# One block for the heads and the MLP: the first batch's MLP rows prepared during the last batch, its products between the last three heads

**Profiler page.** The page is one execution under the profiler, slowest core; times in us unless marked ns, Lnnn a source line. Parts: engine busy times, 40 slices in busy tenths (PEclk is TensorE's granted clock), DMA queues, the critical chain, the costliest instruction groups (busy, mean ns, idle before and its releaser), DMA issues. The chain is left out here.

```text
span 1578.3 us, 25677 instructions
## 1 busy us (share of the span) xinstructions
PE 1530.7 (97%) x8368; PEld 1333.7 (84%) x8368; DVE 1310.9 (83%) x2813; ACT 1132.5 (72%) x2517; POOL 979.3 (62%) x1220
## 2 busy tenths in 40 slices
PE   6899999999999999999999999999999889999997
PEld 5788888888888888888888888888888767888885
DVE  7788888888888888888888888888888748788876
ACT  5777787777777877777787778777777755555552
POOL 5566766776676667666766676677666734444454
PEclk9999999999999999999999999999999999999998
DMA  8454555456554645465555546554655630111100
GB/s 285 82 82 85 92 119 88 88 88 123 96 92 88 114 87 93 86 124 94 90 108 93 94 91 119 95 88 87 128 91 102 137 101 27 41 40 54 40 14 27
DMA packets 457013, 144.81 MB, mean 92 GB/s; under 512 B 435376, under 2 KB 447664, under 8 KB 456880
## 3 DMA queue, kind: packets, MB, share of 16 engines
q1 hardware_dynamic: 456880, 143.18, 46.5%
HBM read 25.70 MB, written 8.39 MB: 22 GB/s over the span
## 5 line engine op out<-in xcount | busy, mean ns | idle before, releaser
L406 POOL TENSOR_TENSOR half_lo<-probs,half_hi 128x512 f16<-128x512 f32 (+3 forms) x512 | 500.2, 1008 | 17.2 <-DMA turned_lo<-half_lo 15.3
L400 POOL TENSOR_SCALAR probs<-probs,row_inv 128x512 f32<-128x512 f32 (+3 forms) x512 | 265.6, 539 | 389.2 <-DVE row_inv L705 389.2
L509 ACT ACTIVATE probs<-probs,neg_max 128x512 f32<-128x512 f32 (+3 forms) x512 | 284.9, 557 | 273.0 <-DVE neg_max L702 272.4
L702 DVE CUSTOM_DVE_ANT_0 probs<-probs,key_rel 128x512 f32<-128x512 f32 (+3 forms) x512 | 270.4, 547 | 55.9 <-DVE probs L696 1.2
L696 DVE TENSOR_SCALAR probs<-ring 128x512 f32<-128x512 f32 (+1 forms) x384 | 227.3, 592 | 5.3 <-POOL half_lo L406 3.3
L476 ACT CAST half_hi<-probs 128x512 f16<-128x512 f32 (+3 forms) x512 | 207.7, 458 | 3.2 <-DMA turned_hi<-half_hi 1.6
L482 ACT ACTIVATE pT_hi<-turned_hi 128x1664 fp32r<-128x1664 f16 x128 | 204.4, 1597 | 2.0 <-DMA turned_hi<-half_hi 2.0
L1056 POOL TENSOR_TENSOR kept_lo<-hid,kept_hi 128x512 fp32r<-128x512 f32 x64 | 106.8, 1697 | 148.6 <-ACT kept_hi L1120 148.6
L683 DVE TENSOR_SCALAR pT_lo<-turned_lo 128x1664 fp32r<-128x1664 f16 x128 | 175.6, 1372 | 4.1 <-DMA turned_lo<-half_lo 3.9
L787 PE MATMUL ring<-kT_hi,qT_hi 128*128 128x512 f32 (+3 forms) x512 | 168.1, 328 | 6.2 <-DVE kT_lo L669 5.7
L860 PE MATMUL ring<-pT_lo,v_hi 128*128 128x512 f32 (+3 forms) x512 | 166.3, 325 | 0.0
(11 more groups left out here) (166 smaller groups left out, 4076.7 us busy)
## 6 DMA issues: line engine op xcount, KB each, us to landing
xin<-x SPq DMA_DIRECT2D x8, 512.0 KB, 4.7
out<-y_out SPq DMA_DIRECT2D x8, 512.0 KB, 2.9
attn_T<-out_T SPq DMA_DIRECT2D x7, 512.0 KB, 3.9
x<-x SPq DMA_DIRECT2D x7, 512.0 KB, 4.0
attn_in<-attn_T SPq DMA_DIRECT2D x7, 512.0 KB, 5.2
wq_raw<-wqT SPq DMA_DIRECT2D x4, 512.0 KB, 9.4
wk_raw<-wkT SPq DMA_DIRECT2D x4, 512.0 KB, 9.9
wv_raw<-wvT SPq DMA_DIRECT2D x4, 512.0 KB, 10.4
```

The source lines that it names most:

```text
L400: pool.tensor_scalar(blk, blk, row_inv[:, n:n + 1], PROB_SCALE, ALU.mult, ALU.mult).then_inc(probs_ready, 1)
L406: pool.tensor_tensor(half[1][:, cols], probs[:, AREA[i]:AREA[i] + WIDTH[i]], half[0][:, cols], ALU.subtract).then_inc(half_lo_ready, 1)
L509: act.activation(blk, blk, ACT.Exp, bias=neg_max[:, i:i + 1], scale=-1.0, accum_out=row_sum[:, n:n + 1]).then_inc(exp_done, 1)
L702: dve.tensor_tensor_reduce(blk, blk, key_rel[:, S - WIDTH[i]:S], -SLOPE[h], 3e38, ALU.add, ALU.min, neg_max[:, i:i + 1]).then_inc(max_read ...
```

**Timings so far.**

| | before |
|---|---|
| time, median of 3 runs | 1585.63 us |
| the profiled execution's own time | 1580.33 us |
| its span | 1578.3 us |
| TensorE busy | 1530.7 us (97%) |
| VectorE busy | 1310.9 us (83%) |
| ScalarE busy | 1132.5 us (72%) |
| GpSimd busy | 979.3 us (62%) |

**Task.**

```python
mod = (silu(c) @ wmod).reshape(8, 6, 1, 256)          # sa, ca, ga, sb, cb, gb
ga, gb = sign(ga) * max(|ga|, 0.25), sign(gb) * max(|gb|, 0.25)
h = layernorm(x) * (1 + ca) + sa
q, k, v = (h @ W.T).reshape(8, 512, 16, 128)          # W = Wq, Wk, Wv
s = clip(q @ k.T / sqrt(128), -1024, 1024) + alibi_causal_mask
z = softmax(s) @ v
x = x + ga * einsum("bqhd,ohd->bqo", z, Wo)
h = layernorm(x) * (1 + cb) + sb
u = silu(h @ w_gate) * (h @ w_up)                      # 1024 wide
u = keep the 2 of every 4 with the largest |u|
out = x + gb * (u @ w_down)
```

**Modification.** Both stages become one block: each engine runs its part of the heads' stage and goes on with its part of the MLP. The MLP takes over the heads' PSUM banks, identity and constants, and its SBUF tiles lie over heads' tiles that are no longer read. In the last batch, the transposes and the residual of batch 0's attention move from slot 14 to slot 4, and its statistics, layer norm, transposes and modulation run in slots 5 to 14, where the other batches prepare the next batch. The gate and up weights are loaded in four chunks from slot 8 on, and most of their high parts and one low part are made in slots 10 to 13. After the last slot's scores, the eight units of batch 0 alternate with the last heads' attends and output projections. The down weights are loaded in the middle of it, and a wait for the last output's eviction stands ahead of batch 1.

The core of the diff, without the changes of indentation alone:

```diff
+FIRST_TURN = LAST * H + 4
+GATE_UP_FROM = HEADS - 8
+GATE_UP_HI_IN_SLOT = {HEADS - 6: 0, HEADS - 4: 1, HEADS - 3: 2}
...
-    if h == H - 2 and b < LAST:
+    if h == H - 2:
         uses += [("ln", b + 1, k) for k in range(KT)]
...
-    if h == H - 2 and b == LAST:
+    if g == FIRST_TURN:
         uses += [("x1", B, k) for k in range(KT)]
...
 # SyncE, heads
+            if GATE_UP_FROM <= g < GATE_UP_FROM + 4:
+                n = g - GATE_UP_FROM
+                sp.wait_ge(ring_filled, USE["q", GATE_UP_FROM - 1] + 1)
+                for m, w in enumerate((wg, wu)):
+                    sp.dma_start(gate_up_stage[n][:, :, m, :],
+                                 w.rearrange("p (k n) -> p k n", k=KT)[:, :, n * 256:(n + 1) * 256]).then_inc(gate_up_staged[n], 16)
             if g == HEADS - 1:
-                    sp.wait_ge(ring_filled, USE["k", HEADS - 1] + 1)
-                    for n, (w, k, _) in enumerate(gate_up_chunks):
-                        sp.dma_start(gate_up_stage[n], w[:, k * 1024:(k + 1) * 1024]).then_inc(gate_up_staged[n], 16)
+                sp.wait_ge(ring_filled, USE["q", HEADS - 1] + 1)
+                load_first()
             turn_probs(g)
...
 # GpSimd, heads
-                if b < LAST and h == 9:
+            if h == 9:
                 layernorm_scale(b + 2)
-                if b < LAST and 10 <= h < 10 + TT:
-                    layernorm([h - 10])
-                if b < LAST and h == H - 2:
+            if 10 <= h < 10 + TT:
+                layernorm([h - 10], xin if b < LAST else first_hat)
+            if h == H - 2:
                 h_lo(b + 2, [0])
...
-            gate_up_lo(0)
-            layernorm_scale(B + 1)
-            layernorm(range(TT), x1_first)
-            gate_up_lo(2)
-            h_lo(B + 1, [0])
+        gate_up_lo(3)
...
 # ScalarE, heads' slot
+            if g == HEADS - 1:
+                gate_up_his(3)
...
+            if not ahead:
+                pT_hi(g)
             half_hi(g, 0)
...
+            if g in GATE_UP_HI_IN_SLOT:
+                gate_up_his(GATE_UP_HI_IN_SLOT[g])
...
 # VectorE, heads' slot
+            if h == 5 and b == LAST:
+                dve.wait_ge(ring_freed, USE["x1", B, 1] + 1)
-                if 5 <= h < 5 + TT and b < LAST:
+            if 5 <= h < 5 + TT:
                 statistics(b + 2, [h - 5])
-                if h == 5 + TT and b < LAST:
+            if h == 5 + TT:
                 mean_and_variance(b + 2)
+            if HEADS - 5 <= g < HEADS - 3:
+                gate_up_lo(0, [g - (HEADS - 5)])
...
 # TensorE, heads
-            attend(HEADS - 2)
-            project_out(HEADS - 2)
-            turn_x("h2", 0, B + 1)
-            attend(HEADS - 1)
-            project_out(HEADS - 1)
...
 # SyncE, MLP
+        store_attention = heads.sync(sp, lambda: load(1, after=False))
+        for c in range(CT):
+            sp.wait_ge(heads.gate_up_lo_ready[c], (CT + 1, 1)[c])
+            sp.dma_start(wd_raw[c][:, :, :], ...).then_inc(staged[c], 16)
         load(2)
+        store_attention(LAST, heads.out_T_last)
...
 # GpSimd, MLP
+        layernorm_scale(1)
+        for c in range(CT):
+            pool.wait_ge(stage_hi, c + 1)
+            pool.tensor_tensor(wd[1][c][:, :, :], wd_raw[c][:, :, :], wd[0][c][:, :, :].bitcast(F32),
+                               ALU.subtract).then_inc(down_weights_ready, 1)
+        kept_lo(0, 0)
...
 # ScalarE, MLP
+        def first_batch():
+            tail.z_hi(HEADS - 2)
+            unit(0, 0, 0)
+            unit(0, 0, 1)
+            silu_of(0, 0, 2)
+            tail.pT_hi(HEADS)
+            magnitude(0, 0, 2)
+            unit(0, 0, 3)
+            silu_of(0, 1, 0)
+            normalize(1)
+            magnitude(0, 1, 0)
+            tail.z_hi(HEADS - 1)
+            unit(0, 1, 1)
+            down_weight_hi(0)
+            modulate(1, KT)
+            silu_of(0, 1, 2)
+            down_weight_hi(1)
+            magnitude(0, 1, 2)
+            act.wait_ge(unit_done, unit_no(0, 1, 3) + 1)
+            h_hi(1)
+            unit(0, 1, 3)
+            tail.take_out()
+            kept_his(0, 0)
...
 # VectorE, MLP
+        def first_batch():
+            tail.gate_up_lo(1)
+            tail.z_lo(HEADS - 2)
+            hidden(0, 0, 0, reused=False)
+            tail.gate_up_lo(2)
+            hidden(0, 0, 1, reused=False)
+            pick_mods(1, after=False)
+            hidden(0, 0, 2, reused=False)
+            residual(1, 0)
+            statistics(1)
+            tail.pT_lo(HEADS)
+            hidden(0, 0, 3, reused=False)
+            hidden(0, 1, 0, reused=False)
+            tail.z_lo(HEADS - 1)
+            rank_part(0, 0, 0)
+            hidden(0, 1, 1, reused=False)
+            rank_part(0, 0, 1)
+            hidden(0, 1, 2, reused=False)
+            h_lo(1)
+            rank_part(0, 0, 2)
+            hidden(0, 1, 3, reused=False)
+            rank_part(0, 0, 3)
...
 # TensorE, MLP
+        def first_batch():
+            gate_up(0, 0, 0, reused=False)
+            tail.project_out(HEADS - 3)
+            tail.attend(HEADS - 2)
+            gate_up(0, 0, 1, reused=False)
+            tail.project_out(HEADS - 2)
+            gate_up(0, 0, 2)
+            pe.wait_ge(ring_freed, USE["z", HEADS - 2] + 1)
+            turn_attn(1)
+            gate_up(0, 0, 3)
+            gate_up(0, 1, 0)
+            pe.wait_ge(x1_ready, 1)
+            tail.attend(HEADS - 1)
+            gate_up(0, 1, 1)
+            pe.wait_ge(ring_freed, USE["z", HEADS - 1] + 1)
+            turn_h(1)
+            gate_up(0, 1, 2)
+            gate_up(0, 1, 3)
+            tail.project_out(HEADS - 1)
...
+        first_batch()
+        pe.wait_ge(heads.out_taken, KT * (B + 1))
         pe.wait_ge(down_weights_ready, 2)
         batch(1, y=False, down_free=False)
```

More of the change, by code:

```diff
@@ L102 @@
 USES = [("ln", 0, 0), ("ln", 0, 1), ("q", 0), ("k", 0), ("v", 0)] + sum([slot_uses(g) for g in range(HEADS)], []) \
-    + [("z", HEADS - 2), ("h2", 0, 0), ("h2", 0, 1), ("z", HEADS - 1)]
+    + [("z", HEADS - 2), ("z", HEADS - 1)]
 USE = {use: n for n, use in enumerate(USES)}
@@ L128 @@
 ATTENTION_AT, SMALL_FROM = offsets(ATTENTION_FROM, ATTENTION)
-X1_FIRST_AT = ATTENTION_AT["wq_hi"]
-GATE_UP_STAGE_AT = [X1_FIRST_AT + 4096 * (1 + n) for n in range(4)]
-MLP_FROM = X1_FIRST_AT + 4096
+DEAD = ATTENTION_AT["wq_hi"]
+GATE_UP_STAGE_AT = [DEAD + 8192 * n for n in range(4)]
+MLP_AT = {"silu": DEAD + 4096, "x2": DEAD + 12288, "attn_in": DEAD + 20480, "x1_hat": DEAD + 28672,
+          "wd_hi0": DEAD, "wd_hi1": DEAD + 8192, "wd_lo0": DEAD + 16384, "wd_lo1": DEAD + 24576,
+          "hid0": ATTENTION_AT["wk_hi"], "hid1": ATTENTION_AT["wk_hi"] + 8192,
+          "mag0": ATTENTION_AT["wk_lo"], "mag1": ATTENTION_AT["wk_lo"] + 8192,
+          "beats": ATTENTION_AT["wo_hi"], "wins": ATTENTION_AT["wo_hi"] + 6144, "y_T": ATTENTION_AT["wo_hi"] + 10240,
+          "x1": ATTENTION_AT["wo_lo"], "kept0_hi": ATTENTION_AT["v_hi"], "kept0_lo": ATTENTION_AT["v_lo"],
+          "kept1_hi": ATTENTION_AT["pT_hi"], "kept1_lo": ATTENTION_AT["pT_hi"] + 8192, "y_out": ATTENTION_AT["turned_hi"]}
+class Names:
+    pass
 class Shelf:
@@ L821, in project @@
                 terms = []
                 for k in range(KT):
-                    terms += split_passes(w[0][:, k, cols], w[1][:, k, cols], hT[0][:, k, :], hT[1][:, k, :])
-                accumulate(bank[:, :], terms).then_inc(ring_filled, 1)
-            def project_v(n):
-                await_weight(2, n)
-                bank = claim(("v", n))
-                pair = n % H // 2
-                cols = slice(pair * 2 * DH, (pair + 1) * 2 * DH)
+                    terms += split_passes(hT[0][:, k, rows], hT[1][:, k, rows], wv[0][:, k, cols], wv[1][:, k, cols])
@@ new lines, in project_v, with scores @@
+                mm = accumulate(bank[:, t * 256:(t + 1) * 256], terms)
+            mm.then_inc(ring_filled, 1)
+        def scores(g):
+            pe.wait_ge(ring_freed, USE["k", g] + 1)
+            for n, blocks in enumerate(BANKS):
+                bank = claim(("s", g, n))
+                for i in blocks:
+                    rows = slice(i * P, (i + 1) * P)
+                    cols = slice(AREA[i] - BANK_COLS[n][0], AREA[i] - BANK_COLS[n][0] + WIDTH[i])
+                    mm = accumulate(bank[:, cols], split_passes(qT[0][:, rows], qT[1][:, rows],
+                                                                kT[0][:, 0:WIDTH[i]], kT[1][:, 0:WIDTH[i]]))
+                mm.then_inc(ring_filled, 1)
@@ new lines, in attend @@
+        def attend(g):
+            pe.wait_ge(pT_hi_ready, g + 1)
+            pe.wait_ge(pT_lo_ready, g + 1)
+            bank = claim(("z", g))
+            for j in range(TT):
+                at_keys = slice(4 * j, 3 * (TT - 1) + j + 1, 3)
+                vj = [t[:, g // 2 % 2, j, g % 2 * DH:(g % 2 + 1) * DH] for t in v]
+                for n, (l, r) in enumerate(split_passes(vj[0], vj[1], pT[0][:, at_keys, :], pT[1][:, at_keys, :])):
```

(214 more changed lines are left out.)

1831 lines of the change are left out of this document (856 added, 975 removed).

**Forecast.** TensorE was taken to bound the kernel on both sides of the seam, waiting only where the blocks meet. Gain 16.6 us less 2.0 coming back is 14.6 us: 1571.0 us, range 1566.5 to 1577.0.

**Outcome.** Run time went down by 0.64%.

The changed kernel takes 1574.95 us, the median of four runs (1574.19 to 1576.4); the kernel before took 1585.25 us in the same comparison. The ratio is 0.9936, with a 95% interval of 0.9924 to 0.9949: faster by 8 to 12 us. The profiled execution took 1574.19 us, with a span of 1572.1 us.

A forecast was written before the change was run, and what follows sets the result against it.

The forecast's parts named there:

- What there was to gain: Where the two blocks meet, 13.6 us of listed TensorE waits plus 3.0 us of lower clock: 16.6 us on the path.
- The clock's part: From 1249.4 to 1278.0 us, about 6.0 of TensorE's 16.63 busy us ran at half speed and would take 3.0.
- That nothing else lay on the path: At the seam, 16.6 us lie on the path and no more, as the products themselves stay.
- What keeps the heads' waits off the path: Eight gate_up units between the steps TensorE waits for; most copies should then be done in time, and TensorE keep its clock.
- The rival: In-order ScalarE and VectorE chain holds TensorE about 2 us at some eleven steps, giving back 22 us: 1591 us; slower: 0.04.
- The work moved into the last batch's slots is paid by other engines: In the last batch's slots, VectorE has 3.2 and ScalarE 5.5 us of room in 20 us; pieces about one a slot.
- What comes back: Ahead of batch 1, TensorE waits for the last output's eviction: 2 us, about the mean of three waits for zT_lo.

**Why the prediction was nearly right, and which step missed.**

The change is faster by 10.3 us (1585.25 to 1574.95 us) because eight gate and up units now lie between the steps at which TensorE used to wait for the last three heads. This was shown by undoing it: with everything else kept, but the heads finished first and the units made behind them, the kernel took 1581.43 us, against 1569.18 us for the interleaved order, and in neither does the last output's eviction stand behind the last unit's magnitude. Where TensorE worked 16.63 of 28.60 us at a granted clock of 0.82, it now works 32.27 of 33.11 us at 1.00.

- **What there was to gain: right, but for 2.0 us.** The prediction put it at 16.6 us: 13.6 us of listed waits, and 3.0 us that a lower clock cost. The waits were as listed. The clock's part was 3.1 us by the starts of the matmuls before: twelve of an attend took 3.37 us from the first start to the last at 1.2 GHz and 1.84 at 2.4; the twelve of the first unit, seven of them at 1.2 GHz, took 4.36 us up to the next unit's start, and the next twelve, at 2.4 GHz, 2.75 us. That nothing else lay on the path did not hold: the kernel before also waited 1.4 us for VectorE's products and 0.6 us for normalized rows in the next MLP batch, and the changed kernel, held by its one long wait, did not.
- **What keeps the heads' waits off the path: right.** The interleaved order left two short waits, 0.5 and 0.3 us. The rival, that each of some eleven steps holds TensorE for 2 us, did not come about.
- **The work moved into the last batch's slots is paid by other engines: right for TensorE, which is busy for 20.00 of 20.00 us there,** but by itself it brought little. With the heads first, the waits came to 14.2 us, against 15.6 over the same steps before: of the 4.5 us that the early preparation and the single block removed, 3.1 went into longer waits for other copies, the longest now 4.5 us instead of 2.7.
- **What comes back: wrong.** The prediction put TensorE's wait for the last output's eviction, ahead of the second MLP batch, at 2 us, like one of the waits for the low part of a head's result. It was 7.3 us. The eviction's own two instructions take 1.25 us; the prediction did not follow what stands ahead of it on ScalarE: a magnitude that waits for a product that VectorE makes only behind 2.53 us of subtractions and 2.5 us of sums. Behind it ten matmuls ran at 1.2 GHz, 4.42 us instead of 2.3: 2.1 us more, which the prediction put at nothing, as it had TensorE keep its clock.

The sum with what was measured: 13.6 + 3.1 - 7.3 - 0.8 = 8.6 us up to batch 1's first matmul. From the last but one attention store to that matmul the traces have 173.09 and 164.20 us, 8.9 less. Up to the first result it is 9.7 us; on the way the kernel before waited 2.0 us for products and normalized rows, and the changed one lost the 2.1 us to the clock, so that 0.9 us of this are not accounted for. The range held the time (1574.95 us in 1566.5 to 1577.0); the forecast of 1571.0 us missed by 4 us, and the mis-sized term is 5.3 us. With the clock behind it and the two short waits, 8.2 us of losses were left out; that the forecast missed by only about half of that is luck, as the 2.0 us of other waits and the unexplained rest came in on the other side.

That this term is for the most part the eviction's place, and not a lack of time on VectorE, was shown three ways. With the eviction put ahead of the last unit's magnitude the wait was 1.9 us and the kernel took 1569.18 us, near the forecast. With only the product ahead of the sums the wait was 4.7 us and the kernel took 1569.66 us. With only TensorE's wait moved to the first down product, which is the first to need those accumulators, it took 1570.32 us, and no wait appeared at the down product; what was left was 1.8 us for VectorE's subtraction and 1.1 us for normalized rows. The Trainium skill, in "PSUM — Partial Sum Buffer", section "Engine vs sequencer instructions", calls the queues of ScalarE, VectorE and GpSimd strict FIFO. The trace agrees: the eviction's operands came from products that started by 1286.80 us, and it started at 1293.16, behind the magnitude.

Two points stay open. All three of these kernels gained more against the changed kernel in the median (5.8, 5.3 and 4.6 us) than in one trace each between the last but one attention store and the first store of the result (3.6, 3.0 and 3.3 us); the interval of the one with the product ahead of the sums overlaps that of the changed kernel, and the order among the three is not settled. And the 3.2 us that the early preparation and the single block brought with the heads first are seen in the times, while the same distance in one trace shows 0.4.

**What to carry to other kernels.**

Where two stages meet, put the next stage's independent products between the steps that wait; preparing their operands early is needed for that, but gains little alone. Then price every wait that is left by walking back through the queue of the engine that releases it, across engines, and not by the length of the releasing instruction. And place a wait ahead of the first instruction that needs it, not ahead of the batch.

**What the runs showed of the hardware.**

- VectorE's subtraction of two SBUF operands took 2.8 times its median while GpSimd subtracted. The low part of one 128x512 tile took 1933 ns, the first in batch 0, and 678 at the least; GpSimd's subtraction of the down weights ran from 1285.93 to 1288.31 us, over its start at 1286.92. In the kernel before, the same fourteen subtractions took 683 to 693 ns. The Trainium skill, in "SBUF — State Buffer", section "Who interferes with whom", says that a VectorE instruction with two SBUF inputs contends with a GpSimd instruction that reads SBUF, and the trace agrees. The longest of the fourteen subtractions, against the shortest and the median, in the changed kernel (ns min/median/max):

```profile
L1255 DVE TENSOR_TENSOR hT_lo<-h_full,hT_hi x14: 678/690/1933, 1286.9 to 1508.4; 128x512 fp32r<-128x512 f32 x14
```

- Which of the two started first showed in a wait of TensorE. Near the end of the heads VectorE and GpSimd each subtract one half of the same input. From the start of VectorE's part to the matmul that waits for probs, behind it on VectorE, 3.32 us passed in the changed kernel, where VectorE started first, and 3.92 us with the eviction moved ahead, where GpSimd was 0.02 us earlier. That is 0.6 of the 1.0 us by which that wait is longer there. First the changed kernel:

```profile
1251.20 0.96 DVE L706 TENSOR_TENSOR hT_lo<-h_full,hT_hi 128x512 fp32r<-128x512 f32 x1
1251.57 1.74 POOL L440 TENSOR_TENSOR hT_lo<-h_full,hT_hi 128x512 fp32r<-128x512 f32 x1
```

```profile
1248.63 1.29 POOL L440 TENSOR_TENSOR hT_lo<-h_full,hT_hi 128x512 fp32r<-128x512 f32 x1
1248.65 1.82 DVE L706 TENSOR_TENSOR hT_lo<-h_full,hT_hi 128x512 fp32r<-128x512 f32 x1
```

- A wait can also cost what it does to the clock. Behind TensorE's wait of 7.3 us the granted clock was 0.71 over 7.54 us, and behind one of 4.7 us 0.84 over 9.54 us, both mixes of 1.2 and 2.4 GHz. The length of the wait alone does not decide it: behind a wait of 1.9 us, with the eviction moved ahead, the clock was 1.00, and behind one of 1.8 us, with only TensorE's wait moved, it was 0.77 over 7.45 us.
